# Self-attention's rows normalised by ScalarE with scale and bias, the bias made by GpSimd

## The edit

For units 0 to 15 the subtraction and scaling leave VectorE. ScalarE computes `rstd * hid + nbias` in one activation after it has copied the shift in step t, and GpSimd makes `nbias = -mean * rstd` (128x1) in step t-1, directly after the reciprocal root that it depends on. Units 16 to 31 stay where they were.

```diff
@@ VectorE, step
                 r = row_unit(t, 4)
-                if r is not None and r not in POOL_ROWS:
+                if crossing(t - 4) and r not in POOL_ROWS:
                     normalise(r)
@@ ScalarE
+            def normalise(r):
+
+                act.wait_ge(nbias_done, r + 1)
+                if r < 2 * GB:
+                    act.wait_ge(single_full, single_at["self_x", 2 + r // GB] + 1)
+                else:
+                    act.wait_ge(row_ps, r - 2 * GB + 1)
+                nc.scalar.activation(xh[r // GB % 2][:, r % GB, :], hid[:, r, :], ACT.Identity, bias=nbias[:, r:r + 1],
+                                     scale=rstd[:, r:r + 1]).then_inc(act_xh_done, 1)
@@ ScalarE, step, after the shift's copy and before MID
                     copy_row(r)
+                r = self_row(t)
+                if r is not None:
+                    normalise(r)
                 for work in MID.get(t, ()):
@@ GpSimd
+            def row_bias(r):
+
+                pool.wait_ge(rstd_done, NG + r + 1)
+                nc.gpsimd.tensor_scalar(nbias[:, r:r + 1], moments[:, r, 0:1], rstd[:, r:r + 1], -1.0, ALU.mult,
+                                        ALU.mult).then_inc(nbias_done, 1)
@@ GpSimd, step
                 r = row_unit(t, 3)
                 if r is not None:
                     row_root(r)
+                    if r < B:
+                        row_bias(r)
                     if r in POOL_ROWS:
                         normalise(r)
@@ TensorE's wait for a row
+            elif r < B:
+                eng.wait_ge(act_xh_done, r + 1)
             else:
-                eng.wait_ge(xh_done, NG + r + 1 - (len(POOL_ROWS) if r > POOL_ROWS[-1] else 0))
+                eng.wait_ge(xh_done, NG + r - B + 1 - (len(POOL_ROWS) if r > POOL_ROWS[-1] else 0))
```

More of the change, by code:

```diff
@@ L206, in build @@
         moments = sb("moments", [128, B, 2])
-        rvar, rstd = sb("rvar", [128, B]), sb("rstd", [128, B])
+        rvar, rstd, nbias = sb("rvar", [128, B]), sb("rstd", [128, B]), sb("nbias", [128, B])
         xh = [sb(f"xh{q}", [128, GB, C]) for q in range(2)]
@@ L264, in build @@
         pool_xh_done = sem("pool_xh_done")
+        nbias_done, act_xh_done = sem("nbias_done"), sem("act_xh_done")
         zero_k, zero_first_q, zero_q = sem("zero_k"), sem("zero_first_q"), sem("zero_q")
@@ L895, in normalise @@
                 dve.wait_ge(rstd_done, NG + r + 1)
[L896 to L899, removed]
+                dve.wait_ge(row_ps, r - 2 * GB + 1)
                 b = r % B
```

## The computation

```python
def _layernorm(x, axis=-1, eps=1e-05):
    m = jnp.mean(x, axis=axis, keepdims=True)
    v = jnp.var(x, axis=axis, keepdims=True)
    return (x - m) / jnp.sqrt(v + eps)

x = x + self_attention(_layernorm(x), Wq, Wk, Wv)
x = x + cross_attention(_layernorm(x), ctx_1024, ctx_1024, ...)   # the rows of the change
x = x + ffn(x)
```

## The kernel as it stood

| what | value |
|---|---|
| median of 3 runs | 223.0 us (221.91 to 225.71) |
| the profiled execution | 221.44 us, its span 219.4 us |
| mean granted TensorE clock | 0.968 of full speed |
| busy share of the span | PE 84%, DVE 80%, GpSimd (POOL) 75%, ScalarE (ACT) 59% |
| 66 to 126 us, VectorE's normalisation (L901) | 15 rows, 489 ns each, 7.3 us |
| 66 to 126 us, VectorE's row maxima (L1026) | 31, 1220 ns each; idle before them 4.6 us |
| 66 to 126 us, ScalarE's exponentials (L820) | 31, 1022 ns each; idle before them 9.6 us |
| 80 to 100 us, busy of 20 us | PE 18.10, DVE 18.24, ACT 15.73, GpSimd 18.17 |
| starts of GpSimd's `hid` addition (L1236) | 85.35, 89.25, 93.15, 97.05 us |

### One profiled run, no edit

The page is one execution under the profiler, slowest core; times in us unless marked ns, Lnnn a source line. Parts: engine busy times, 40 slices in busy tenths (PEclk is TensorE's granted clock), DMA queues, the critical chain, the costliest instruction groups (busy, mean ns, idle before and its releaser), DMA issues.

```text
span 219.4 us, 7006 instructions
## 1 busy us (share of the span) xinstructions
PE 184.6 (84%) x2504; PEld 118.1 (54%) x2504; DVE 176.3 (80%) x419; ACT 129.0 (59%) x281; POOL 164.0 (75%) x342
## 2 busy tenths in 40 slices
PE   7694888739989998998998888899998999974990
PEld 2451434626676765765666656667775555341430
DVE  6799747954788998989889979988978886778772
ACT  2105210255787887877886867677768674632662
POOL 7569396792878999989899878767576566860895
PEclk9999799995999999999999999999999999979999
DMA  5762733053345335327524424320000000010001
GB/s 147 189 191 67 203 84 96 4 147 99 80 125 140 78 84 148 99 65 190 147 71 128 121 54 125 97 57 3 6 6 4 1 3 24 24 48 0 25 27 49
DMA packets 23080, 17.86 MB, mean 81 GB/s; under 512 B 3485, under 2 KB 22534, under 8 KB 23046
## 3 DMA queue, kind: packets, MB, share of 16 engines
q1 hardware_dynamic: 22518, 17.15, 29.5%
q10 hardware_dynamic: 528, 0.26, 0.4%
HBM read 3.41 MB, written 1.05 MB: 20 GB/s over the span
## 4 chain that ended last, share of the span: by engine, by line
PE 46%; DVE 24%; POOL 11%; issue 7%; ACT 4%; SPq 3%; DMA 3%; POOLq 0%; DVEq 0%; ACTq 0%
DVE smax L1026 12%; PE ps_x L634 9%; PE ps_both L600 8%; PE ps_pair L538 6%; PE ps_pair L618 4%; PE ps_pair L579 3%; PE ps_both L577 3%; POOL two L1207 3%; DVE xh L980 2%; PE ps_y L672 2%; DMA hid<-in_x 2%; POOL one L1209 2%; SPq L377 2%; PE ps_pair L498 2%; PE ps_pair L572 2%
## 5 line engine op out<-in xcount | busy, mean ns | idle before, releaser
L1026 DVE TENSOR_REDUCE smax<-ps_both 128x8 f32<-128x1024 f32 x61 | 74.5, 1222 | 16.0 <-PE ps_both L600 15.2
L820 ACT ACTIVATE probs<-ps_pair 128x1024 f32<-128x1024 f32 x64 | 65.4, 1022 | 24.0 <-PE ps_pair L618 23.6
L634 PE MATMUL ps_x<-probs,vpad 128*32 128x128 f32 x1024 | 35.4, 280 | 0.0
L600 PE MATMUL ps_both<-kst,qst 62*128 62x128 bf16 x488 | 25.0, 221 | 10.8 <-DVE smax L1026 7.0
L600 PEld LDWEIGHTS ps_both<-kst,qst 62*128 62x128 bf16 x488 | 15.3, 95 | 26.3 <-DVE smax L1026 18.5
L634 PEld LDWEIGHTS ps_x<-probs,vpad 128*32 128x32 f32 x1024 | 26.6, 111 | 4.2 <-issue 1.0
L618 PE MATMUL ps_pair<-qst,kst 64*128 64x128 bf16 x512 | 26.1, 219 | 1.7 <-ACT probs L820 1.3
L538 PE MATMUL ps_pair<-xt,wt 128*128 128x512 f32 x32 | 16.5, 664 | 5.4 <-ACT xt L734 5.4
L1136 POOL TENSOR_TENSOR rstd<-rvar,minus_half 128x1 f32<-128x1 f32 x32 | 18.3, 572 | 2.7
L577 PE MATMUL ps_both<-experts_s,vself 128*128 128x512 f32 x32 | 17.5, 631 | 3.1 <-DVE acc L1014 3.1
L1245 POOL CAST shift<-smax 128x16 bf16<-128x16 f32 x32 | 6.3, 196 | 18.1 <-DVE smax L1026 13.8
(11 more groups left out here) (143 smaller groups left out, 369.2 us busy)
## 6 DMA issues: line engine op xcount, KB each, us to landing
kst<-part SPq DMA_DIRECT2D x48, 128.0 KB, 2.6
qst<-part SPq DMA_DIRECT2D x48, 128.0 KB, 2.5
qst<-shift_t SPq DMA_DIRECT2D x64, 4.0 KB
out<-hid SPq DMA_DIRECT2D x8, 128.0 KB, 1.8
hid<-in_x SPq DMA_DIRECT2D x1, 768.0 KB, 6.0
experts_s<-in_L_ffn_expert_weights SPq DMA_DIRECT2D x1, 512.0 KB, 4.2
hid<-in_x ACTq DMA_DIRECT2D x1, 256.0 KB, 3.8
constants_s<-in_constants SPq DMA_DIRECT2D x1, 192.0 KB, 3.2
```

What stands on the lines that cost most here:

```text
L600: ins = pe.matmul(banks[a][:, N * p:N * p + N], qst[rows, ring, GB * half + p, cols], kst[rows, ring, GB * half + p, cols], start=True, st ...
L634: last = pe.matmul(ps_x[32 * j:32 * j + 32, N * a:N * a + N], vpad[u % 2][:, 4 * a + j, 32 * s:32 * s + 32], probs[u % 2][:, j // 2, a, (2 ...
L820: nc.scalar.activation(probs[u % 2][:, half, :, :, :].rearrange("m a p n -> m (a p n)"), ps[:, :, :].rearrange("m k n -> m (k n)"), ACT.Ex ...
L1026: nc.vector.tensor_reduce(smax[u % 2][:, :, GB * half:GB * half + GB], ps_both[:, :, :].rearrange("n a (p m) -> n a p m", p=GB), AX.X, ALU ...
```

## Timing with the edit

Slower: a run takes 1.8% more time than it did.

| | before | after |
|---|---|---|
| median | 222.72 us (221.91 to 225.71) | 226.66 us (226.42 to 227.06) |
| ratio | | 1.0176, 95% interval 1.0141 to 1.0211 |
| profiled execution, its span | 221.44 us, 219.4 us | 226.85 us, 225.1 us |
| one step of self-attention | 3.90 us | 4.22 us |
| two casts of the shift on GpSimd (see below) | 62.43 and 131.01 us | 62.05 and 134.42 us |

The change made the kernel 3.9 us slower. The last row marks one and the same pair of instructions in both traces, GpSimd's casts ahead of the first and two steps behind the last step with a bias: the stretch between them grew from 68.58 to 72.37 us, by 3.79 us.

What follows compares the result with a forecast made beforehand. GpSimd, without room, was taken to bound self-attention after the change: twelve steps at 0.17 us (2.0 us) plus two at 0.33 (0.7 us) make 2.7 us on 223.0, about 225.7 us; range 222.3 to 228.3 us.

Steps and rivals of the forecast that it cites:

- GpSimd is the engine without room, so the bias reaches the end: Self-attention: GpSimd runs its whole step back to back; its late shift and addition to hid make TensorE and VectorE wait.
- The bias itself adds 0.33 us per step: GpSimd behind the root: bias starts 0.66 us after it, copy of vpad about 0.19 later, against 0.52 before.
- The reason given for the first part: GpSimd: an instruction needing the one before starts 0.09 us after its end, so the bias starts 0.57 + 0.09 us after the root.
- GpSimd has 0.16 us of slack per step: Shift's cast starts 0.56 us after the addition to hid, 0.40 where GpSimd is late; 0.17 us of the bias exceeds this.
- The prediction's other way out: Slow side in self-attention: all of the 0.33 us counts in every step, giving 228 us; no separate chance given.
- Two steps absorb it, two with a second addition cost 0.33 us: Of sixteen steps, two with longer GpSimd waits absorb the bias; the last two, already late, cost 0.33 us each, 0.7 together.
- The loop of TensorE's score halves and VectorE's maxima: Self-attention: maxima alternate with score matmuls on one pair of banks; with MID's projections this holds the step at 3.90 us.
- VectorE's relief is worth 0.1 us per step at best: Self-attention: 0.49 us per step leaves VectorE, mostly beside TensorE's work, so at best some 0.1 us comes back.
- VectorE's saving doesn't reach the end: Self-attention: TensorE and VectorE wait for GpSimd's late shift and addition to hid, so the 0.49 us saving is lost.
- ScalarE's activation of about 0.35 us fits into its idle time: Self-attention: ScalarE stands idle 0.29 us there, waiting for the projection, and again before the exponentials.

## Afterwards

### Why the prediction was right in its direction, and short by a third in its size

The main cause: **GpSimd paces self-attention in the kernel after, and the 128x1 bias lengthens its step from 3.90 to 4.22 us.** It adds 0.48 us to GpSimd's work in a step, 0.36 us where it stands and 0.12 us in the next step, and a gap ahead of the shift gives 0.16 us back. The bias put on GpSimd alone, with nothing else changed, took 229.5 us (ratio 1.031); the whole change with the bias made by VectorE instead took 222.7 us (0.997, interval up to 1.001). So the whole loss is GpSimd's.

- *GpSimd is the engine without room, so the bias reaches the end.* Right. In the kernel after, the chain of waits through self-attention is GpSimd's alone: shift, variance, root, bias, vpad, split, hid. TensorE waits for its shift (8.5 us from 62 to 130 us), and VectorE's maxima wait for TensorE.
- *The bias itself adds 0.33 us per step.* This is the term that was too small: it added 0.48 us. Behind the root the forecast was nearly right: root to copy of vpad was 0.52 us, and is 0.67 + 0.21 = 0.88 us, 0.36 us more. What the prediction put at nothing is a second place: in the step after one with a bias, the variance starts 0.30 us after the shift's second operation and not 0.18, 0.12 us more. The reason given for the first part, that the bias has to wait for the root that it needs, was wrong too. An independent tensor_scalar on a constant, put in the same place of the kernel before, started 0.66 us after the root as well; moved behind the copy of vpad, the bias started 0.10 us after that copy's end, while copies and casts start before the end of the one ahead. It is the kind of instruction that pays, at both places: with a 128x1 copy there the step grew by 0.12 us and the variance stayed at 0.18 to 0.19 us, with a 128x1 tensor_scalar the step grew by 0.28 us and the variance moved to 0.30.
- *GpSimd has 0.16 us of slack per step, the gap between its addition to hid and the shift's cast, so only 0.17 us are left.* The 0.16 us did come back: the gap closed from 0.56 to 0.40 us. So 0.48 - 0.16 = 0.32 us were left in an ordinary step, where 0.17 was forecast. Over the eleven steps that were ordinary in both kernels that is 3.6 us, where 2.0 us were forecast over twelve. But it was not time that GpSimd had free in the kernel before, which is part luck: the 128x1 copy, which needs only 0.12 us, lengthened the step by all of it and left the gap at 0.56 us. The prediction's other way out, with all of the 0.33 us in every step, was right for the step by accident, and not for the total.
- *Two steps absorb it, two with a second addition cost 0.33 us.* Half right. The step with the longest wait absorbed it and gave back 0.32 us (4.54 to 4.22 us), and the last one with a bias cost only 0.13 us; the two with the second addition, where there is no gap to close, cost 0.49 and 0.48 us. The first step cost 0.20 us, and 0.75 us came back in the step behind the last bias (4.76 to 4.01 us), which the prediction hadn't counted. So it is 3.79 us in the stretch for 2.7 forecast, and 226.66 us for 225.7; without that last 0.75 us the forecast would have been further off.
- *The loop of TensorE's score halves and VectorE's maxima, with the projections of `MID`, holds the step at 3.90, and VectorE's relief is worth 0.1 us per step at best.* The size holds as a bound, the loop is another. In the kernel before VectorE's normalisation ended 0.07 to 0.09 us after GpSimd's cast of the split, in each of the sixteen steps of self-attention. From there a loop closes through VectorE and GpSimd: normalisation's end to the second maxima 0.41 us (88.12 to 88.53), maxima 1.22, to the shift's cast 0.06, cast to variance 0.46, to the root 0.31, to vpad 0.52, to the split's cast 0.24, that cast 0.61, to the normalisation's end 0.07. The sum is 3.90 us, the step. With the 128x1 copy in that loop the step grew by the copy's 0.12 us and the 0.56 us gap stayed, so GpSimd belongs to what holds the step. That the normalisation closes the loop is read from the rows and was not tested by a run of its own. One step of the kernel with the copy speaks for it: where the normalisation began before the cast (121.08 and 121.25 us) and lasted only 0.34 us, the gap was 0.40 us and the step 3.90 us in spite of the copy. The Trainium skill, "SBUF — State Buffer", section "Who interferes with whom", says that a VectorE tensor_scalar in a mode that uses both ports and a GpSimd instruction lock each other out of a shared pair of ports for a whole instruction. The trace agrees in this: the normalisation is held to the end of GpSimd's cast.
- *VectorE's saving doesn't reach the end.* Right. With the normalisation on ScalarE and GpSimd's work as before the step was 3.85 to 3.88 us, so another limit stands close behind: with the bias on VectorE the chain from 84 to 93 us is TensorE's alone, with no waits to speak of (0.1%). With no bias made anywhere the stretch of 68.58 us, between two marked casts around self-attention's biases, shrank by 0.8 us, where it grew by 3.8 us with the bias on GpSimd.
- *ScalarE's activation of about 0.35 us fits into its idle time.* The activation took 0.49 us, not 0.35, and ScalarE waited 6.8 us in all for the bias; neither cost anything that could be measured. With the activation on ScalarE and the bias on VectorE the kernel was as fast as before, and with the bias later still (9.4 us of waiting) it was no slower. The Trainium skill, "ScalarE: Activation LUTs", section "What ACT_TABLE_LOAD costs", gives 280 ns + 0.833 ns per element for an activation whose bias is a pointer, and 93 ns for a further pointer operand; an estimate from that page for 128 elements is 480 ns, and the trace has 494.

What stays open: why an extra 128x1 tensor_scalar makes the variance of the next step start 0.12 us later. It isn't GpSimd's being late, and it isn't how long the moments that the variance waits for have been there. With the bias on VectorE, in a step where GpSimd is late, they had ended 0.47 us ahead of the shift's second operation, and the variance started at 0.19 us; with the bias behind vpad they ended 0.07 us after that operation's start in one step, and the variance started at 0.30 us. Nor does it follow every tensor_scalar: in cross-attention of the kernel before GpSimd runs one of 128x128, and the variance of the next step starts at 0.19 us, though GpSimd waits there for VectorE's maxima in between. No run took this apart.

### What to carry to other kernels

Before work is moved to an engine that runs back to back, add up its starts, not its durations: a tensor_scalar on 128x1 elements cost a step 0.28 to 0.32 us here, a copy 0.12. Look for its price in the next step too, where 0.12 us of it lay. A gap in that engine's row is slack only if it shrinks when the engine gets an instruction more. Look also at where two engines' instructions keep ending together; here VectorE's normalisation kept ending just behind a GpSimd cast, and by the rows the step of the whole stage hung on it. If a small term must be made, give it to an engine that has room: 0.2 us on VectorE, from which 0.48 had just been taken, cost nothing that could be measured.

### What the runs showed of the hardware that was not expected

- On GpSimd a tensor_scalar starts 0.08 to 0.10 us after the end of the instruction before it, dependent or not (root 0.57 us, then 0.66 to 0.67 us to the bias, or to the spare operation; vpad 0.29 us, then 0.39 to the bias). A copy starts 0.05 us before that end. The exception is the variance, a tensor_scalar too: it starts 0.18 us after an operation of 0.22, and 0.30 us after it only in the steps behind one with an extra 128x1 tensor_scalar (64 of 64). The Trainium skill, "Perfetto Trace Analysis", section "GPSIMD Engine Instruction", advises to time this engine by the spacing of starts and not by durations; the trace agrees: a copy listed at 0.19 us cost 0.12.
- VectorE's normalisation of 128x128 lasted 0.34 us alone and, where a GpSimd copy or cast was already running, 0.37 to 0.75 us, ending 0.07 to 0.09 us after the end of the cast. Where it came first it lasted 0.35 us, and GpSimd's 128x1 operation took 0.33 us in place of 0.27 beside it.
